# Fewer looked-up features, more gathered ones, and all copies for the feature products on ScalarE

**Trace summary.** One profiled execution on the slowest core, in us unless ns is written; L12 is line 12 of the kernel. 1 busy time (PEld: TensorE's weight loads), 2 busy tenths in 40 slices (PEclk: granted clock), 3 DMA queues, 4 the chain that ended last, 5 costly groups with the idle time before them and its releaser, 6 DMA issues.

```text
span 487.0 us, 10091 instructions
## 1 busy us (share of the span) xinstructions
PE 409.4 (84%) x4064; PEld 402.0 (83%) x4064; DVE 349.8 (72%) x681; ACT 229.3 (47%) x350; POOL 285.5 (59%) x300
## 2 busy tenths in 40 slices
PE   0366868895989994996899999698699999899997
PEld 0265858895989994896899999598699999899996
DVE  3988537899378993797468998498557999745650
ACT  2322126635255573546155666345254657544542
POOL 6888781188868888288846888388865850000000
PEclk9996798999899997999799999799799999999999
DMA  7744433298465876199367569279457567296512
GB/s 235 223 113 148 128 109 99 89 278 257 116 193 156 224 231 200 52 279 299 92 204 234 160 209 292 68 247 301 109 167 232 167 209 236 110 296 220 187 47 86
DMA packets 39007, 88.89 MB, mean 183 GB/s; under 512 B 6512, under 2 KB 16944, under 8 KB 38448
## 3 DMA queue, kind: packets, MB, share of 16 engines
q1 hardware_dynamic: 32816, 81.94, 53.7%
q0 software_dynamic: 6144, 6.30, 6.6%
HBM read 79.83 MB, written 8.39 MB: 181 GB/s over the span
## 4 chain that ended last, share of the span: by engine, by line
PE 59%; DVE 16%; issue 9%; POOL 7%; DMA 3%; ACT 3%; SPq 1%; ACTq 0%; DVEq 0%; POOLq 0%
PE h1p L660 12%; PE h1p L661 12%; PE h1p L662 12%; DVE hot L623 5%; PE misc L660 5%; POOL emb L434 5%; PE misc L662 5%; PE misc L661 5%; PE misc L691 4%; PE misc L710 3%; DVE wsplit L554 3%; POOL hot L405 2%; PE misc L679 1%; DMA wraw<-w_dram 1%; DMA b3s<-b_dram 1%
## 5 line engine op out<-in xcount | busy, mean ns | idle before, releaser
L434 POOL DMA_INDIRECT emb<-tables_dram,idx x192 | 205.6, 1071 | 52.4 <-issue 42.4
L554 DVE TENSOR_TENSOR wsplit<-wraw,wsplit 128x512 fp32r<-128x512 f32 x224 | 148.5, 708 | 62.7 <-ACT wsplit L457 50.6
L457 ACT CAST wsplit<-wraw 128x1024 fp32r<-128x1024 f32 x112 | 117.5, 1049 | 109.5 <-PE h1p L662 73.7
L660 PE MATMUL h1p<-xhi,wsplit 128*128 128x256 f32 x512 | 149.6, 292 | 7.5 <-issue 3.7
L662 PE MATMUL h1p<-xhi,wsplit 128*128 128x256 f32 x512 | 147.2, 287 | 1.0 <-issue 1.0
L661 PE MATMUL h1p<-xlo,wsplit 128*128 128x256 f32 x512 | 147.3, 288 | 0.5 <-issue 0.5
L660 PEld LDWEIGHTS h1p<-xhi,wsplit 128*128 128x128 f32 x512 | 101.0, 197 | 8.3 <-issue 8.1
L661 PEld LDWEIGHTS h1p<-xlo,wsplit 128*128 128x128 f32 x512 | 101.0, 197 | 1.5 <-issue 1.4
L662 PEld LDWEIGHTS h1p<-xhi,wsplit 128*128 128x128 f32 x512 | 100.6, 196 | 1.2 <-issue 1.1
L405 POOL TENSOR_SCALAR hot<-xb,vals 128x256 fp32r<-128x256 int32 x54 | 62.2, 1152 | 21.1 <-PE misc L691 19.4
L623 DVE TENSOR_SCALAR hot<-xb,vals 128x256 fp32r<-128x256 int32 x202 | 68.6, 408 | 2.4 <-DMA xb<-xt_dram 2.1
(11 more groups left out here) (47 smaller groups left out, 600.1 us busy)
## 6 DMA issues: line engine op xcount, KB each, us to landing
wraw<-w_dram SPq DMA_DIRECT2D x112, 512.0 KB
wraw<-tables_dram SPq DMA_DIRECT2D x16, 512.0 KB
xb<-xt_dram SPq DMA_DIRECT2D x16, 256.0 KB
gram_scratch<-dg SPq DMA_DIRECT2D x4, 1024.0 KB
out_dram<-res SPq DMA_DIRECT2D x16, 256.0 KB
emb<-tables_dram,idx POOLq DMA_INDIRECT x192
gc<-gram_scratch SPq DMA_DIRECT2D x16, 64.0 KB
gc<-gram_scratch SPq DMA_DIRECT2D x16, 60.0 KB
```

The lines of the kernel that those rows point to most:

```text
L434: nc.gpsimd.indirect_dma_start(emb[:, n % 2, k, t, f * D:(f + 1) * D], None, tables, bass.IndirectOffsetOnAxis(ap=idx[:, BT * n + t, 2 * k ...
L457: nc.scalar.copy(whi(u % RING, w), wraw[:, u % RAWS, 0:w]).then_inc(s_whi, 1)
L554: last = nc.vector.tensor_tensor(wlo(u % RING)[:, part], wraw[:, u % RAWS, part], whi(u % RING)[:, part].bitcast(fp32), ALU.subtract)
L660: nc.tensor.matmul(dst, whi(slot)[:, cols], hi, start=start, stop=False, skip_group_check=True)
```

**Timings so far.**

| | before |
|---|---|
| time, median of 3 runs | 490.23 us (489.03 to 491.22) |
| profiled execution: its time, its span | 488.84 us, 487.0 us |
| PE (TensorE) busy | 409.4 us, 84%, 4064 matmuls |
| DVE (VectorE) busy | 349.8 us, 72% |
| ACT (ScalarE) busy | 229.3 us, 47% |
| POOL (GpSimd) busy | 285.5 us, 59% |
| mean granted TensorE clock | 0.947 of full |
| moved by DMA | 88.89 MB, mean 183 GB/s |

**Computes.**

```python
F, V, D, B = 32, 1000, 64, 1024        # features, rows of a table, width, batch
H1, H2, OUT = 1024, 512, 1000
e = emb_tables[jnp.arange(F)[None, :], x]        # (B, F, D)
gram = jnp.einsum('bid,bjd->bij', e, e)
iu, ju = jnp.triu_indices(F, k=1)
h = jnp.concatenate([e.reshape(B, F * D), gram[:, iu, ju]], axis=1)
h = jax.nn.relu(h @ W1 + b1)
h = jax.nn.relu(h @ W2 + b2)
return jax.nn.sigmoid(h @ W3 + b3)
```

**Patch.** Tiles 12 to 15 are looked up in the first block only; the others look up tiles 14 and 15, and gather 14 tiles (7 transposed pairs) in place of 12. GpSimd makes no comparisons any more, and puts one short iota between every two gathers; the one-hot buffer holds two features in place of three. For a transposed pair ScalarE writes all four z copies, one weight step after xhi and once VectorE has written xlo; before, each of the two engines wrote two of them. The list is reordered: in the first block each look-up is followed by a transposed pair, and two more tiles of layer 1 (6 and 7) come before the products; in the others tiles 8 to 13 stand between the products and the pairs. Left out below are the declarations and the renamed semaphores that go with it.

```diff
@@ -9,12 +9,11 @@
 BLOCKS = B // NB
 BT = NB // P
 KT = F * D // P
-GP = 6
-GT = 2 * GP
-LOOKS = KT - GT
-SLOTS = GP + LOOKS
+GT = 14
+LOOKED_UP = ((12, 13, 14, 15),) + ((14, 15),) * (BLOCKS - 1)
+GATHERED = tuple((KT - len(tiles)) // 2 for tiles in LOOKED_UP)
 VC = 8
-HOTS = 3
+HOTS = 2
 QB = NB // 4
 GROUPS = QB // 16
 CROSS = 4
...
@@ -52,75 +51,64 @@
             yield ("out", n, k)
 
     def first_block():
-        for k in range(LOOKS):
+        for k in range(4):
             yield ("ones", 0, 2 * k)
             yield ("ones", 0, 2 * k + 1)
-            yield ("look", 0, GT + k)
-            if k > 0:
-                yield from emb(0, GT + k - 1)
-        yield ("tr", 0, 0)
-        yield from emb(0, GT + LOOKS - 1, 0)
-        yield ("tr", 0, 1)
-        yield from emb(0, 1)
-        yield ("tr", 0, 2)
-        yield from emb(0, 2)
-        yield ("tr", 0, 3)
-        yield from emb(0, 3)
+            yield ("look", 0, 12 + k)
+            yield ("tr", 0, k)
+            yield from emb(0, 12 + k, k)
         yield ("tr", 0, 4)
         yield from emb(0, 4)
         yield ("tr", 0, 5)
-        yield from emb(0, 5)
+        yield from emb(0, 5, 6, 7)
 
     def later_block(n):
-        yield from emb(n, 12, 0)
-        yield ("ones", n, 4)
-        yield ("look", n, 13)
+        yield from emb(n, 14, 0)
+        yield ("tr", n, 1)
         yield from emb(n, 1)
         yield from l2(n - 1, 0)
-        yield ("tr", n, 1)
-        yield ("ones", n, 5)
-        yield from emb(n, 13)
+        yield ("tr", n, 2)
+        yield ("ones", n, 2)
+        yield from emb(n, 2)
+        yield ("ones", n, 3)
         yield from l2(n - 1, 1)
-        yield ("tr", n, 2)
-        yield from emb(n, 2)
-        yield ("ones", n, 6)
+        yield ("look", n, 15)
+        yield from emb(n, 3)
         yield from l2(n - 1, 2)
-        yield ("look", n, 14)
-        yield ("ones", n, 7)
-        yield from emb(n, 3)
+        yield ("tr", n, 3)
+        yield from emb(n, 4)
         yield from l2(n - 1, 3)
-        yield ("tr", n, 3)
-        yield from emb(n, 14)
+        yield ("tr", n, 4)
+        yield from emb(n, 15)
         yield from l3(n - 1, 0)
-        yield ("look", n, 15)
-        yield from emb(n, 4)
-        yield ("tr", n, 4)
+        yield ("tr", n, 5)
+        yield from emb(n, 5)
         yield from l3(n - 1, 1)
-        yield ("tr", n, 5)
-        yield from emb(n, 15, 5)
+        yield ("tr", n, 6)
+        yield from emb(n, 6, 7)
 
     def products(n):
         more = n + 1 < BLOCKS
         yield ("gram", n)
-        yield from emb(n, 6)
+        yield from emb(n, 8)
         if more:
             yield ("ones", n + 1, 0)
-        yield from emb(n, 7)
+        yield from emb(n, 9)
         if more:
             yield ("ones", n + 1, 1)
-        yield from emb(n, 8)
+        yield from emb(n, 10)
         yield ("move", n)
         yield from l3(n - 1, 2)
+        yield from emb(n, 11)
+        if n > 0:
+            yield from emb(n, 12)
+        yield ("pairs", n)
         if more:
-            yield ("ones", n + 1, 2)
-        yield from emb(n, 9, 10)
-        if more:
-            yield ("look", n + 1, 12)
-        yield from emb(n, 11)
+            yield ("look", n + 1, 14)
+        if n > 0:
+            yield from emb(n, 13)
         if more:
             yield ("tr", n + 1, 0)
-            yield ("ones", n + 1, 3)
-        yield ("pairs", n)
         for k in range(CROSS):
             yield ("pair", n, k)
         yield ("h1", n)
...
@@ -137,26 +125,9 @@
         yield from l3(BLOCKS - 1, k)
 
 
-def first_on_gpsimd(h):
-
-    return VC if h < 2 * LOOKS or h % (2 * LOOKS) < 2 else 5
-
-
-def shared_before(h):
-
-    return sum(first_on_gpsimd(i) < VC for i in range(h))
-
-
 def gathers_before_period(n):
 
-    return 4 * GT * n + 6 * (n - 1)
-
-
-def gathers_before(h, c):
-
-    n, at = divmod(h, 2 * LOOKS)
-    ready = gathers_before_period(n) + {2: 4, 3: 12, 4: 18, 5: 25, 6: 31, 7: 36}[at] + 2 * (c - first_on_gpsimd(h))
-    return min(BLOCKS * 4 * GT, ready)
+    return sum(8 * pairs for pairs in GATHERED[:n]) + 3 * (n - 1)
 
 
 def recsys_kernel(nc, x, xt, tables, w1, w2, b2, w3, b3, ident_in, out):
...
@@ -395,48 +370,28 @@
             nc.gpsimd.tensor_copy(vals[:], vali[:]).then_inc(s_vals, 1)
             pool.wait_ge(s_vals, 1)
 
-            def compare(h, c):
-
-                i, f = divmod(h, 2)
-                if c == first_on_gpsimd(h):
-                    pool.wait_ge(s_xb[i % 2], 16 * (i // 2 + 1))
-                    if h >= HOTS:
-                        pool.wait_ge(s_used, used_after(*LOOKED[(h - HOTS) // 2]))
...
-
-            comparisons = [(h, c) for h in range(2 * len(LOOKED)) for c in range(first_on_gpsimd(h), VC)]
-            gathers = [(n, k, t, f) for n in range(BLOCKS) for k in range(GT) for t in range(BT) for f in range(2)]
-            made = gaps = close = 0
+            gathers = [(n, k, t, f) for n in range(BLOCKS) for k in range(2 * GATHERED[n])
+                       for t in range(BT) for f in range(2)]
+            gaps = 0
             for g, (n, k, t, f) in enumerate(gathers):
                 for period in range(1, BLOCKS):
                     if g == gathers_before_period(period):
                         pool.wait_ge(s_gram, GROUPS * period)
-                while made < len(comparisons) and gathers_before(*comparisons[made]) <= g:
-                    compare(*comparisons[made])
-                    made += 1
-                    close = 0
-                if close == 2:
+                if g > 0 and g % 2 == 0:
                     gaps += 1
                     nc.gpsimd.iota(gap[:], [[1, 256]], base=0, channel_multiplier=0).then_inc(s_gap, 1)
                     pool.wait_ge(s_gap, gaps)
-                    close = 0
-                close += 1
                 m = k // 2
                 if g == 0:
                     pool.wait_ge(s_idx, 1)
                 if (n, k, t, f) == (1, 0, 0, 0):
                     pool.wait_ge(s_idx, 2)
-                if n >= 2 and (k % 2, t, f) == (0, 0, 0):
-                    pool.wait_ge(s_t, GP * (n - 2) + m + 1)
+                if n >= 2 and (k % 2, t, f) == (0, 0, 0) and ("tr", n - 2, m) in TR:
+                    pool.wait_ge(s_t, TR["tr", n - 2, m] + 1)
                 nc.gpsimd.indirect_dma_start(
                     emb[:, n % 2, k, t, f * D:(f + 1) * D], None, tables,
                     bass.IndirectOffsetOnAxis(ap=idx[:, BT * n + t, 2 * k + f:2 * k + f + 1], axis=0),
                 ).then_inc(s_emb[n % 2][m], 16)
-            for h, c in comparisons[made:]:
-                compare(h, c)
 
 
         @block.scalar
...
@@ -457,11 +412,16 @@
                     nc.scalar.copy(whi(u % RING, w), wraw[:, u % RAWS, 0:w]).then_inc(s_whi, 1)
 
             def transposed_hi(n, m):
-                act.wait_ge(s_t, GP * n + m + 1)
-                nc.scalar.copy(xhi[:, two_tiles(m), :], bank_of("tr", n, m))
-                for t in range(BT):
-                    last = nc.scalar.copy(z_of(m, 0, t), by_quad(n, m, 0, t))
-                last.then_inc(s_zeven, 1)
+                act.wait_ge(s_t, TR["tr", n, m] + 1)
+                nc.scalar.copy(xhi[:, two_tiles(m), :], bank_of("tr", n, m)).then_inc(s_xhi, 1)
+
+            def transposed_by_quad(n, m):
+
+                act.wait_ge(s_xlo, SLOT["tr", n, m] + 1)
+                for odd in range(2):
+                    for t in range(BT):
+                        last = nc.scalar.copy(z_of(m, odd, t), by_quad(n, m, odd, t))
+                last.then_inc(s_ztr, 1)
 
             def looked_up_hi(n, k):
 
...
@@ -512,13 +472,18 @@
 
             for u in range(AHEAD):
                 weight_hi(u)
+            to_quads = None
             for kind, n, *k in ITEMS:
                 if (kind, n, *k) in STEP:
                     weight_hi(STEP[kind, n, k[0]] + AHEAD)
+                    if to_quads is not None:
+                        transposed_by_quad(*to_quads)
+                        to_quads = None
                 if kind == "look":
                     looked_up_hi(n, k[0])
                 if kind == "tr":
                     transposed_hi(n, k[0])
+                    to_quads = (n, k[0])
                 if kind == "gram":
                     if n > 0:
                         act.wait_ge(s_gdw, 16 * n)
...
@@ -556,24 +521,20 @@
                 last.then_inc(s_wlo, 1)
 
             def transposed_lo(n, m):
-                dve.wait_ge(s_zeven, SLOT["tr", n, m] + 1)
+                dve.wait_ge(s_xhi, TR["tr", n, m] + 1)
                 nc.vector.tensor_tensor(xlo[:, two_tiles(m), :], bank_of("tr", n, m),
                                         xhi[:, two_tiles(m), :].bitcast(fp32), ALU.subtract).then_inc(s_xlo, 1)
-                for t in range(BT):
-                    last = nc.vector.tensor_copy(z_of(m, 1, t), by_quad(n, m, 1, t))
-                last.then_inc(s_zodd, 1)
 
             def looked_up_lo(n, k):
```

(58 more changed lines are left out.)

**Forecast.** TensorE was taken to set the pace in the later blocks, with waits around each block's feature products. Terms -10.2 - 6 - 5 + 1 = -20 us gave 470 us, range 458 to 483 us, chance of faster 0.88.

**Outcome.** New time over old: 1.105, so slower.

| | before | changed |
|---|---|---|
| time, median of 10 runs each | 490.03 us (483.37 to 491.22) | 544.42 us (534.64 to 555.62) |
| ratio to before | 1 | 1.105 (95% interval 1.097 to 1.113) |
| profiled execution: its time, its span | 488.84 us, 487.0 us | 551.34 us, 549.4 us |
| matmuls, TensorE busy | 4064, 409.4 us | 3980, 456.1 us |
| mean granted TensorE clock | 0.947 | 0.845 |

The change made the kernel 10% slower, with 84 matmuls fewer. Every ratio in this document compares the faster of the repeated executions, so it can differ a little from the quotient of two medians. The page of the changed kernel, busy tenths in 40 slices of 13.7 us, shows where: two stretches in which the granted clock is down for four to five slices, VectorE has little to do, and GpSimd never rests.

The account below looks back on a forecast made before the run.

Parts of the forecast that it names:

- GpSimd loses 54 comparisons ... for 24 more gathers and their spacers: On GpSimd: 54 comparisons of 1.15 us leave, 24 gathers of 1.07 us and spacers come; 5 us counted as gain.
- The strongest way to slower: gathers at a true interval of 1.9 us make each product stage wait.: Gathers at 1.9 instead of about 1.5 us: 56 last 106 us, period 113 us, kernel near 500 us; slower had chance 0.05.
- 10.2 us less on TensorE.: TensorE, in stages where it is full: 6 of 16 look-ups leave, 3 transposed pairs come, 10.2 us less.
- the 2.87 us of the forecast: On TensorE: one step of 24 matmuls is worth 2.87 us.
- The products' wait for VectorE shrinks by 6 us.: Layer 1 of the products waits 18.8 us for low halves; VectorE's comparisons and copies leave, 6 us less for three blocks.
- The first block costs 1 us more.: First block: two more steps (5.7 us) before its products hide less of their memory trip; earlier transposes, so 1 us charged.
- ScalarE's added copies for the feature products find idle time.: On ScalarE: 108 copies against 48 find idle time; no cost in the sum.
- one expectation: Follow-up theory 1: an unbroken stream of gathers, one per 1.43 us, starves TensorE of instructions; comparisons had broken it up.

**Why the prediction was wrong.**

The main cause of the loss: GpSimd's gathers (indirect DMAs of embedding rows), with only a 0.36 us iota between every two and no longer a comparison of about 1.15 us, follow each other so closely, one every 1.44 us in the last two of the four blocks of the batch, that TensorE cannot keep its pace. It started 178 matmuls in 70 us (25 in a typical 10 us, 84 when free), most of them at half the clock, until these gathers ended. Two runs isolate it. In the kernel before, moving the 54 comparisons from GpSimd to VectorE and nothing else took it from 487.2 us, measured beside it, to 573.2 us. In the changed kernel, making that iota 640 elements wide (about 0.68 us) in the last three blocks took it from 544.4 to 472.7 us. Leaving out the gathers of the last two blocks, and nothing of the other engines' work, brought these blocks from 145.6 and 136.6 us to 93.5 and 93.4.

Point by point:

- *"GpSimd loses 54 comparisons ... for 24 more gathers and their spacers", counted as a gain of 5 us.* This is the step that failed. It priced GpSimd's instructions by their own length and by who waits for their results. The comparisons were also the spacing between the gathers, and the trace before showed it: gathers with comparisons between most pairs came every 1.77 to 1.85 us, and TensorE beside them started a matmul every 0.12 us (84 started in 10 us). What that spacing was worth couldn't be read from a group's row.
- *"The strongest way to slower: gathers at a true interval of 1.9 us make each product stage wait."* The interval came out as assumed, 1.43 to 1.50 us, and the danger lay in just that: it was too short. The side that was named exists as well: with a comparison put between every two gathers of the changed kernel they came every 1.91 to 2.02 us, TensorE waited 82.6 us for them, and the kernel took 536.4 us.
- *"10.2 us less on TensorE."* The matmuls did leave (3980 against 4064). Without gathers in the last two blocks, these took 93.5 us each against 107 and 111 before. That is more than the 3.4 us a block of this term, as waits went too, so the term by itself was not measured. In the changed kernel the 24 matmuls of one chunk of weights took about 9 us in the slow stretch, not the 2.87 us of the forecast.
- *"The products' wait for VectorE shrinks by 6 us."* Right in direction and too small: with the 640 wide iota the wait was 0.2 us, and in the changed kernel none is left, against 18.8 us before.
- *"The first block costs 1 us more."* The first products started at 91.5 us against 89.7; layer 1 of the first block's products started at 115.5 us against 121.4, earlier rather than later. With the same first block the products started at 90.1 and 99.0 us in two other traces, so a difference of 1 us can't be judged here.
- *ScalarE's added copies for the feature products find idle time.* Nothing speaks against it: with the copies shared by both engines again, the kernel took 553.0 us, no better than 544.4.

The sum of the prediction, 470 us, is within 3 us of the changed kernel with the 0.68 us iota between gathers in its last three blocks (472.7 us). That agreement is partly luck: there TensorE still waited 25.1 us for gathers, against 6.6 us before, while the wait for the products gave back 18.6 us where 6 were counted.

The clock is a part of the loss, but not its start. In the stretch from 220 to 230 us the granted clock was 0.64 of full, after TensorE had already been delayed beside the gathers from 219.6 us on at full clock (starts 1.0 and 1.35 us after the one before), and from 230 to 290 us it was 0.50, the 1.2 GHz level. At that level the matmuls start 0.21 us apart, so 24 of them would take 5.0 us; ScalarE's casts of one weight chunk each, which wait for these matmuls, started at 263.9, 272.6 and 282.6 us, 8.7 and 10.0 us apart. The Trainium skill, "TensorE: Matmul & The Clock Gate", section "HAM oscillation — how this bites in real kernels", describes kernels in which TensorE's waits for DMA between groups of matmuls bring its clock down. Here the pauses, about 1 us each, were late starts with no wait named; that they came before the fall agrees with that section, and whether pauses of this kind are what it means, no run shows. What share each has can be estimated from the rows of that trace, from 220 to 290 us: 178 matmuls would start in 21 us at 0.12 us each and in 37 us at 0.21 us each, and they took 70. So about 16 us of this stretch are the lower clock and about 33 us the late starts; no run parted the two.

What stays open is the mechanism. The late starts follow the gather instructions of GpSimd by 0.37 to 0.85 us, but no run parted the writing of descriptors from the transfers that follow. The Trainium skill, "SBUF — State Buffer", section "Who interferes with whom", states that a DMA never contends with a compute engine. No run here tests that sentence as such, since a gather is also an instruction of GpSimd; what the runs show is that TensorE's starts do depend on how densely GpSimd issues gathers. Not only the starts are held up: in the two slow stretches ScalarE got TensorE's signal for finished transposes 12.1 and 9.9 us after their recorded end, where it takes 0.0 to 0.3 us while no gathers run. Whether the matmuls themselves ran late or only their signals came late is not parted either, and that TensorE lacked instructions, as one expectation put it, no run shows.

Open too is when the stall sets in. After the second products the gathers began again at 204.0 us, TensorE kept 79 matmuls in the 10 us from 210, and the late starts began at 219.6. And density alone does not bring the full stall: in the first block of the kernel before, with gathers every 1.49 us, that signal came 3.7 and 5.0 us late twice; in the changed kernel it was never late in the first block (1.48 us) and up to 5.5 us late in the second (1.50 us), and neither block lost more than 2 us against the kernel before.

**What to carry to other kernels.**

Before work is moved off an engine that issues indirect DMAs, look at what lies between these issues, and compare TensorE's matmul rate where they are dense and where they are not; idle time that the profile calls "issue", repeating in step with GpSimd's gathers, was such a stall here. Then set the spacing on purpose: here 0.36 us after every two gathers cost 10%, 0.68 us in all blocks but the first made the same kernel 3.4% faster than the one before, and 0.89 and 1.17 us in all blocks made TensorE wait 34 and 83 us for gathers. Two kernels of the same time (544 and 536 us) can have opposite faults; read the waits before judging a repair by its time.

**What the runs showed of the hardware.**

- TensorE, with no semaphore to wait for, started matmuls late (mostly 0.6 to 1.1 us after the one before, in the slow stretch) beside gathers of GpSimd that came every 1.42 to 1.50 us; three such kernels had 156, 134 and 107 starts 0.25 to 1.4 us after the one before with no cause named. With 1.65 us or more between gathers in all blocks after the first there were 9 to 16, in four kernels. In the one without gathers in its last two blocks there were 15, though its second block had them every 1.53 us: density over one block was not enough there.
- A small change of spacing decides: with the iota between every two gathers 0.36 us long, two 10 us stretches had 29 and 25 matmuls, with 0.68 us 86 each. Where between these two it turns, and whether always at the same spacing, was not measured.
- In the slow stretches ScalarE was released by TensorE's signal 9.9 and 12.1 us after the recorded end of the transposes it waited for (11.2 and 12.5 us in the kernel before with its comparisons on VectorE); with the 0.68 us iota it was at most 0.9 us in all blocks after the first.
- Extra load of VectorE did not prevent it: with 54 more comparisons there, the kernel took 573.2 us.
